# k of the next batch formed and spread earlier, and the normalised rows turned for the gate by transposing transfers

### What is the reference?

```python
q, k, v = heads(layernorm(x) @ wq + bq), heads(ctx @ wk + bk), heads(ctx @ wv + bv)
attn = softmax(q @ k.T / sqrt(16) + neg) * group_prob
x1 = x + (attn @ v) @ wo + bo
xt = layernorm(x1)
probs = softmax(xt @ gate_w + gate_b)      # top 2 of 32, weights normalised
y[t] = sum_k w_k * (gelu(xt[t] @ w1[e_k] + b1[e_k]) @ w2[e_k] + b2[e_k])   # at most C rows an expert
out = x1 + y
```

### What was edited?

In the step of batch a, TensorE forms k ahead of the product with v of unit -2 instead of behind it; ScalarE and VectorE split k earlier, and SyncE issues the eight spreading transfers ahead of the residual's load and the store of x1. The eight TensorE transposes of the normalised rows and ScalarE's copy out of PSUM are gone. In their place SyncE issues two transposing transfers a batch, SBUF to SBUF, at the end of its step; x2T has two buffers. The output product now waits for PSUM bank c to be read by VectorE (cs_done) and no longer for the copy.

```diff
@@ -196,7 +196,7 @@
         xn2 = sb("xn2", [P, TT, D])
         rows = sb("rows", [P, 2, TT, RW])
         rows16 = rows[:, :, :, :].bitcast(F16)
-        x2T = sb("x2T", [P, TT, 4, P], F16)
+        x2T = sb("x2T", [P, 2, TT, 4, P], F16)
         lg = sb("lg", [P, TT, E])
         top = sb("top", [P, TT, 8])
         topi = sb("topi", [P, TT, 8], U32)
@@ -266,7 +266,7 @@
         stat2_done, mv2_done, ve2_done, rs2_done, xn2_done = (sem("stat2_done"), sem("mv2_done"), sem("ve2_done"),
                                                               sem("rs2_done"), sem("xn2_done"))
         row_hi_done, row_lo_done = sem("row_hi_done"), sem("row_lo_done")
-        x2T_done, x2T_copied, gate_done = sem("x2T_done"), sem("x2T_copied"), sem("gate_done")
+        x2T_turned, gate_done = [sem(f"x2T_turned{i}") for i in range(2)], sem("gate_done")
         lg_done, top_done, topi_done = sem("lg_done"), sem("top_done"), sem("topi_done")
         edl_done, oh_done, first_done = sem("edl_done"), sem("oh_done"), sem("first_done")
         count_done, cs_done, pos_done, seen_done = sem("count_done"), sem("cs_done"), sem("pos_done"), sem("seen_done")
@@ -359,6 +359,13 @@
                     if after(UNITS * (b.n - 1)):
                         sp.wait_ge(mult_done, UNITS * (b.n - 1))
                     sp.dma_start(gp[:, b.par, :, :], gp_d[b.n]).then_inc(gp_loaded[b.par], 16)
+                if s.exists():
+                    sp.wait_ge(k_lo_done, s.n + 1)
+                    if after(UNITS * (s.n - 1)):
+                        sp.wait_ge(s_done, UNITS * (s.n - 1))
+                    for h in range(HC):
+                        sp.dma_start(kblk[DH * h:DH * h + DH, s.par, :, :, SK * (h % HB):SK * (h % HB) + SK],
+                                     kc[DH * h:DH * h + DH, :, :, :]).then_inc(k_spread[s.par], 16)
                 c = s.back(2)
                 if c.exists():
                     if after(c.n - 1):
@@ -368,13 +375,14 @@
                 if c.exists():
                     sp.wait_ge(x1_done, c.n + 1)
                     sp.dma_start(o_d[c.n], x1[:, c.par, :, :]).then_inc(x1_stored[c.par], 16)
-                if s.exists():
-                    sp.wait_ge(k_lo_done, s.n + 1)
-                    if after(UNITS * (s.n - 1)):
-                        sp.wait_ge(s_done, UNITS * (s.n - 1))
-                    for h in range(HC):
-                        sp.dma_start(kblk[DH * h:DH * h + DH, s.par, :, :, SK * (h % HB):SK * (h % HB) + SK],
-                                     kc[DH * h:DH * h + DH, :, :, :]).then_inc(k_spread[s.par], 16)
+                c = s.back(3)
+                if c.exists():
+                    sp.wait_ge(row_hi_done, c.n + 1)
+                    sp.wait_ge(row_lo_done, c.n + 1)
+                    if after(c.n - 1):
+                        sp.wait_ge(gate_done, c.n - 1)
+                    for t in range(TT):
+                        sp.dma_start_transpose(out=x2T[:, c.par, t, :, :], in_=rows16[:, c.par, t, 0:2 * D]).then_inc(x2T_turned[c.par], 16)
 
             steps(sp, one_step)
@@ -584,12 +592,6 @@
                         act.wait_ge(proj_done, c.n)
                     act.activation(aT_hi[:, :, :, :].rearrange("p t c q -> p (t c q)"), ps_b[:, :], ACT.Copy).then_inc(aT_hi_done, 1)
                 probs_copy(b, -2)
-                if d.exists():
-                    act.wait_ge(x2T_done, d.n + 1)
-                    if after(d.n):
-                        act.wait_ge(gate_done, d.n)
-                    act.activation(x2T[:, :, :, :].rearrange("p t k q -> p (t k q)"), ps_c[:, :].bitcast(F16),
-                                   ACT.Copy).then_inc(x2T_copied, 1)
                 if b.exists():
                     exp_unit(b, 0)
 
@@ -609,20 +611,21 @@
                     for t in range(TT):
                         ins = act.activation(xn[:, t, :], xin[:, a.par, t, :], ACT.Identity, bias=nb1[:, t:t + 1], scale=rs1[:, t:t + 1])
                     ins.then_inc(xn_done, 1)
-                if b.exists():
-                    exp_unit(b, 1)
-
-                fill_table(s, 2)
-                if a.exists():
-                    act.wait_ge(xnT_done, a.n + 1)
-                    if after(a.n):
-                        act.wait_ge(q_done, a.n)
-                    act.activation(xnT_hi[:, :, :].rearrange("p c s -> p (c s)"), ps_b[:, :], ACT.Copy).then_inc(xnT_hi_done, 1)
+                if a.exists():
                     act.wait_ge(k_done, a.n + 1)
                     if after(a.n):
                         act.wait_ge(k_spread[1 - a.par], 16 * HC * (a.pair + a.par))
                     act.activation(kc[:, :, 0, :], ps_a[:, 0:DC * SK].rearrange("p (c k) -> p c k", c=DC), ACT.Copy,
                                    scale=1.0 / WS).then_inc(k_hi_done, 1)
+                if b.exists():
+                    exp_unit(b, 1)
+
+                fill_table(s, 2)
+                if a.exists():
+                    act.wait_ge(xnT_done, a.n + 1)
+                    if after(a.n):
+                        act.wait_ge(q_done, a.n)
+                    act.activation(xnT_hi[:, :, :].rearrange("p c s -> p (c s)"), ps_b[:, :], ACT.Copy).then_inc(xnT_hi_done, 1)
                 probs_copy(b, 0)
                 if b.exists():
                     exp_unit(b, 2)
@@ -787,8 +790,8 @@
                 probs_v(b, -3)
                 if c.exists():
                     pe.wait_ge(aT_lo_done, c.n + 1)
-                    if d.exists():
-                        pe.wait_ge(x2T_copied, d.n + 1)
+                    if d.exists() and after(d.n):
+                        pe.wait_ge(cs_done, d.n)
                     for t in range(TT):
                         po = ps_c[:, D * t:D * t + D]
                         for k in range(DC):
@@ -803,20 +806,19 @@
                         ins = pe.transpose(ps_a[:, SK * k:SK * k + SK], ctx_in[:, a.par, P * k:P * k + P], cst[0:SK, C_ID:C_ID + SK])
                     ins.then_inc(ctxT_done, 1)
                 if d.exists():
-                    pe.wait_ge(x2T_copied, d.n + 1)
+                    pe.wait_ge(x2T_turned[d.par], 16 * TT * (d.pair + 1))
                     if c.exists():
                         pe.wait_ge(aT_lo_done, c.n + 1)
                     for t in range(TT):
                         po = ps_b[:, E * t:E * t + E]
                         for k in range(DC):
-                            three(po, x2T[:, t, k, :], x2T[:, t, 2 + k, :], g_hi[:, k, :], g_lo[:, k, :], k == 0, False)
+                            three(po, x2T[:, d.par, t, k, :], x2T[:, d.par, t, 2 + k, :], g_hi[:, k, :], g_lo[:, k, :], k == 0, False)
                         ins = pe.matmul(po, c16[:, 3, :], brow16[:, B_G:B_G + E], start=False, stop=True)
                     ins.then_inc(gate_done, 1)
 
                 probs_T(b, -1)
                 if b.exists():
                     scores(b, 1)
-                probs_v(b, -2)
                 if a.exists():
                     pe.wait_ge(cT_lo_done, a.n + 1)
                     for m in range(DC):
@@ -826,6 +828,8 @@
                         ins = pe.matmul(ps_a[:, SK * m:SK * m + SK], brow16[:, B_K + P * m:B_K + P * m + P], c16[:, 3, 0:SK],
                                         start=False, stop=True)
                     ins.then_inc(k_done, 1)
+                probs_v(b, -2)
+                if a.exists():
                     pe.wait_ge(xn_done, a.n + 1)
                     if c.exists():
                         pe.wait_ge(aT_lo_done, c.n + 1)
@@ -887,17 +891,6 @@
                         bv = brow16[:, B_V:B_V + D].rearrange("p (c n) -> p c n", c=DC)[:, :, DH * H0[n]:DH * H0[n] + VW]
                         ins = pe.matmul(po, c16[:, 3, :], bv, start=False, stop=True)
                     ins.then_inc(v_done, 1)
-                if c.exists():
-                    pe.wait_ge(row_hi_done, c.n + 1)
-                    pe.wait_ge(row_lo_done, c.n + 1)
-                    pe.wait_ge(x1_done, c.n + 1)
-                    if d.exists():
-                        pe.wait_ge(cs_done, d.n + 1)
-                    for t in range(TT):
-                        for k in range(4):
-                            ins = pe.transpose(ps_c[:, :].bitcast(F16)[:, P * (4 * t + k):P * (4 * t + k + 1)],
-                                               rows16[:, c.par, t, P * k:P * k + P], c16[:, 0, :])
-                    ins.then_inc(x2T_done, 1)
 
             steps(pe, one_step)
 
@@ -1062,21 +1055,25 @@
                 aggregate_x(a)
 
                 sums(b, 0)
+                if a.exists():
+                    dve.wait_ge(cT_hi_done, a.n + 1)
+                    for k in range(DC):
+                        ins = dve.tensor_tensor(cT_lo[:, k, :, :], bcast(ps_a[:, SK * k:SK * k + SK], 1, 3), cT_hi[:, k, :, :], ALU.subtract)
+                    ins.then_inc(cT_lo_done, 1)
                 if d.exists():
                     dve.wait_ge(gate_done, d.n + 1)
                     if after(d.n):
```

(24 more changed lines are left out.)

### Where does the old version spend its time?

One profiled execution on the slowest core, in us unless ns is written; L12 is line 12 of the kernel. 1 busy time (PEld: TensorE's weight loads), 2 busy tenths in 40 slices (PEclk: granted clock), 3 DMA queues, 4 the chain that ended last, 5 costly groups with the idle time before them and its releaser, 6 DMA issues.

```text
span 3024.2 us, 71858 instructions
## 1 busy us (share of the span) xinstructions
PE 2878.1 (95%) x26306; PEld 2212.0 (73%) x26306; DVE 2052.7 (68%) x5399; ACT 1764.0 (58%) x4355; POOL 1465.4 (48%) x1867
## 2 busy tenths in 40 slices
PE   5789999999999999959999999999999999999998
PEld 3677888888888888837767676767777676767676
DVE  4567888888888888856565656566665656566664
ACT  3568888888888888844444444444444444444443
POOL 2356666666666666643434243433434342434333
PEclk8789999999999999979999999999999999999999
DMA  8762323222222222234545444554545454445542
GB/s 285 270 227 84 86 89 89 86 82 83 82 77 79 77 75 76 70 88 83 108 81 106 85 94 92 98 95 83 104 84 109 80 100 92 93 94 96 97 79 30
DMA packets 429762, 301.54 MB, mean 100 GB/s; under 512 B 267862, under 2 KB 368504, under 8 KB 429412
## 3 DMA queue, kind: packets, MB, share of 16 engines
q1 hardware_dynamic: 349460, 186.08, 23.9%
q0 software_dynamic: 57856, 67.12, 13.4%
q10 hardware_dynamic: 22096, 43.75, 4.0%
HBM read 122.24 MB, written 134.74 MB: 85 GB/s over the span
## 4 chain that ended last, share of the span: by engine, by line
PE 79%; DVE 5%; SPq 5%; ACT 4%; issue 3%; DMA 3%; POOL 0%; ACTq 0%; DVEq 0%; POOLq 0%
PE ps_s L719 9%; PE ps_s L721 8%; PE ps_s L720 8%; PE ps_t L721 6%; PE ps_t L719 6%; PE ps_t L720 6%; PE ps_s L750 5%; SPq L376 5%; PE ps_s L746 4%; PE ps_v L777 4%; ACT sb_ex L547 3%; DVE sb_mn L992 3%; PE ps_v L719 3%; PE ps_v L721 3%; PE ps_v L720 3%
## 5 line engine op out<-in xcount | busy, mean ns | idle before, releaser
L671 ACT ACTIVATE sb_g<-ps_s,sb_b1e 128x512 f32<-128x512 f32 (+1 forms) x768 | 458.5, 601 | 360.5 <-PE ps_s L721 355.3
L515 POOL TENSOR_TENSOR sb_spare<-sb_spare 1x1 f32<-1x1 f32 x320 | 177.8, 556 | 977.1 <-ACT sb_y L681 976.5
L547 ACT ACTIVATE sb_ex<-ps_s,sb_mn 128x77 f32<-128x77 f32 x2048 | 469.4, 341 | 163.1 <-DVE sb_mn L992 163.1
L719 PE MATMUL ps_s<-sb_xT,sb_w_hi 128*128 128x512 f16 (+1 forms) x1536 | 519.3, 338 | 26.6 <-DMA sb_xT<-slot_table 16.0
L516 POOL DMA_INDIRECT out_x<-sb_y,sb_toki x320 | 500.9, 1565 | 59.4 <-issue 59.4
L720 PE MATMUL ps_s<-sb_xT,sb_w_hi 128*128 128x512 f16 (+1 forms) x1536 | 517.6, 337 | 0.0
L721 PE MATMUL ps_s<-sb_xT,sb_w_lo 128*128 128x512 f16 (+1 forms) x1536 | 517.6, 337 | 0.0
L681 ACT ACTIVATE sb_y<-sb_z,sb_eww 128x256 f32<-128x256 f32 x320 | 162.5, 508 | 589.9 <-DVE sb_z L1215 589.9
L1204 DVE TENSOR_TENSOR sb_h_lo<-sb_g,sb_h_hi 128x512 f16<-128x512 f32 (+1 forms) x768 | 450.6, 587 | 26.4
L435 POOL TENSOR_TENSOR sb_pg<-sb_ex,sb_gp 128x616 f32<-128x616 f32 x256 | 355.3, 1388 | 174.5 <-ACT sb_ex L547 171.6
L720 PE MATMUL ps_t<-sb_w_lo,sb_h_hi 128*128 128x256 f16 x1536 | 418.7, 273 | 0.0
(11 more groups left out here) (173 smaller groups left out, 6675.3 us busy)
## 6 DMA issues: line engine op xcount, KB each, us to landing
slot_table<-sb_h_lo ACTq DMA_DIRECT2D x20, 2072.0 KB, 9.2
sb_w1st<-in_w SPq DMA_DIRECT2D x32, 1024.0 KB, 5.6
sb_w2st<-in_w SPq DMA_DIRECT2D x32, 1024.0 KB, 5.4
sb_xin<-in_x SPq DMA_DIRECT2D x64, 256.0 KB
sb_res<-in_x SPq DMA_DIRECT2D x64, 256.0 KB, 3.3
out_x<-sb_x SPq DMA_DIRECT2D x64, 256.0 KB, 2.2
sb_kblk<-sb_kc SPq DMA_DIRECT2D x512, 9.6 KB, 1.9
out_x<-sb_y,sb_toki POOLq DMA_INDIRECT x320, 3.9
```

The source lines that it names most:

```text
L547: ins = act.activation(ex[:, j % 2, SK * h:SK * h + SK], ps_s[:, h // HB, SK * (h % HB):SK * (h % HB) + SK], ACT.Exp, bias=mn[:, j % 2, h: ...
L671: act.activation(g32[:, f % 2, 0:n], up_bank(f)[:, 0:n], ACT.Gelu, bias=b1e[:, par, f:f + 1], scale=1.0 / WS).then_inc(gelu_done, 1)
L719: pe.matmul(o, a_hi, b_hi, start=first, stop=False)
```

### How fast was the old version?

| | before |
|---|---|
| time, median of 3 (range) | 3024.1 us (3021.37 to 3024.73) |
| the profiled execution's own time | 3025.95 us |
| its span | 3024.2 us |
| TensorE (PE) busy | 2878.1 us (95%) |
| VectorE (DVE) busy | 2052.7 us (68%) |
| ScalarE (ACT) busy | 1764.0 us (58%) |
| GpSimd (POOL) busy | 1465.4 us (48%) |
| mean granted TensorE clock | 0.98 |
| attention, 700 to 900 us: PE / DVE / ACT / POOL busy | 193.41 / 163.19 / 167.79 / 134.74 us, clock 1.00 |
| experts, 1400 to 1600 us: PE / DVE / ACT / POOL busy | 198.69 / 126.20 / 88.34 / 73.84 us, clock 1.00 |
| ScalarE's copy of the turned rows (line 591), 700 to 1100 us | 21 of them, 1017 ns each |

### Did it help?

Faster: a run takes 1.2% less time than it did.

The changed kernel took 2985.55 us (2985.36 to 2988.47, four runs) against 3024.41 us before on the same chip: a ratio of 0.9876, with a 95% interval from 0.986 to 0.9891, or 38.9 us less. The forecast was 2986 us.

A forecast was written before the change was run, and what follows sets the result against it. TensorE was taken to bound the attention stage. Transposes of 0.44 us plus waits of 0.14 us make 0.58 us a step, times 64 batches 37 us less: 2986 us, range 2960 to 3035.

The forecast's parts named there:

- TensorE bounds the attention stage, and eight transposes cost it 0.44 us a step: Attention stage: TensorE is busy 193.41 of 200 us, and the eight transposes removed per batch lie on its path, 0.44 us.
- 0.44 us of transposes and 0.14 us of waits add up: Attention steps: removed transposes and the first scores' vanished waits on the spread save 0.58 us a step, 37 us in all.
- Every step is like those from 700 to 1100 us: All 64 batches: each was counted at the same 0.58 us saving, its wait part being 3.0 us over 21 steps.
- ScalarE's copy of 1.02 us helps little: ScalarE, attention stage: losing a copy of 1.02 us helps little, since ScalarE itself often waits.
- The two transfers land about 811.5, barely in time for a gate at 812.0: Gate early in the next step: 0.8 us issue each, second landing about 811.5, so no wait or a short one.
- the estimate of 0.8 us for the issue of 128 rows: SyncE's transposing transfers: each issue takes 0.8 us, so the second begins about 807.6.
- The way to the other side: Gate: second transfer lands at 813.4 or later, 0.5 us net lost per step, about 3056 us; chance of slower 0.22.

### Why was the prediction right, and where its sum was not?

**The main cause.** The kernel is 38.9 us faster above all because k is formed and spread some 4 us earlier against the first scores (11.2 instead of 7.0 us ahead of them), which takes its eight transfers off the critical path; that alone gave 25 us (2998.87 against 3024.13 us). Only with it does TensorE's shorter step count: the transfers in place of the transposes gave another 13 us on top (2985.55 us), but by themselves none (3022.92 us, ratio 0.9993). Both parts had been nearly critical at once. In 48 steps of the kernel before (12 to 60), the last spreading transfer landed 1.3 us after its issue had ended in most of the steps where the landing is recorded, and up to 2.8 us after it in others, while in a quiet step the first scores came 1.9 us after that end. So they had some 0.6 us to spare, and 18 of the 48 steps were longer than a quiet one. With the transposes gone and the spread in its old place, the scores of a quiet step came 1.45 us after that end, with hardly anything to spare, and 31 of the 48 steps were longer than a quiet one.

**The total, 2986 us against 2985.55 us, was right,** and so was what moves it in steady steps. That it is right to half a microsecond is luck: errors in three stretches cancelled.

- *TensorE bounds the attention stage, and eight transposes cost it 0.44 us a step.* Right to the hundredth: the undisturbed step went from 18.87 to 18.91 us down to 18.43 to 18.47 us. Putting the transposes back beside the transfers cost 17.0 us in 48 steps.
- *0.44 us of transposes and 0.14 us of waits add up, 0.58 us in each of 64 steps, 37 us.* In the 48 steady steps nearly so: 21.1 us for the transposes and 8.4 us for the waits on the spread (0.17 us a step), less 4.6 us (0.10 us a step) of short disturbances that the changed kernel has and that the sum had put at nothing, are the measured 24.9 us, where 48 times 0.58 us are 27.8 us. The sum holds for the two parts together only. It must not be read as 28 us for the transfers and 9 us for the early k: with the transfers alone the matmuls' waits on the spread from 700 to 1100 us grew from 3.0 to 9.5 us and nothing was gained, and the early k alone gave 25 us.
- *Every step is like those from 700 to 1100 us.* This is where the sum was mis-sized. Twelve times 0.58 us are 7.0 us, and the first twelve steps gave 11.2 us in the changed kernel and 17.1 us with the early k alone. There, while ScalarE's queue fills the table in DRAM, a step takes up to 27.85 us before the change and TensorE waits up to 5.7 us for one spread. At the other end, the last gate waits 7.28 us for its transfers with no other work left, and the end of the pipeline came out 1.1 us longer: the last four steps and the end gave 1.3 us, where four times 0.58 us are 2.3 us.
- *ScalarE's copy of 1.02 us helps little.* Right: a copy of that shape put back cost 2.2 us in all.
- *The two transfers land about 811.5, barely in time for a gate at 812.0.* Right in the outcome: the waits at the gate on TensorE's matmuls come to 2.5 us between 200 and 1100 us in the profile of the changed kernel. The estimate of 0.8 us for the issue of 128 rows was too low, it is 1.26 us, and in a step where the gate waited the second landed 4.21 us after its issue began. That is 5.5 us after the rows were ready, where the estimate had 4.9 us.
- *The way to the other side, nothing of a late landing is made up.* It did not come about, but it is real: a third transfer ahead of the gate made the kernel 76.6 us slower, 3062.1 us, where the prediction had put such a case at 3056 us.

What made the first twelve steps quicker is only in part shown. These are windows of three profiled executions from 160 to 200 us, where the first steps differ much (length, then busy time of PE, PEld, DVE, ACT and POOL, granted clock, DMA share, GB/s). The kernel before:

```profile
160.00:200.00 40.00, 32.29 (x308) 26.18 (x304) 21.38 (x67) 21.09 (x66) 19.29 (x28) 0.79 0.82 275
```

The early k alone:

```profile
160.00:200.00 40.00, 37.79 (x422) 31.39 (x423) 30.01 (x97) 30.22 (x98) 22.12 (x35) 0.96 0.89 288
```

The changed kernel:

```profile
160.00:200.00 40.00, 36.69 (x327) 29.22 (x327) 24.06 (x72) 22.42 (x73) 18.73 (x27) 0.76 0.95 274
```

TensorE did 422 matmuls there with the early k alone and 308 before. Part of that is the shorter wait: over the stretch from 40 to 220 us, TensorE's matmuls waited 26.9 us for the spread in the kernel before and 21.0 us with the early k alone. The granted clock, 0.96 instead of 0.79, is another part: TensorE was at 1.2 GHz instead of 2.4 for more of the 40 us in the kernel before. The changed kernel waited nearly as little for the spread, 22.7 us, but its granted clock from 40 to 220 us was 0.83, close to the 0.82 before and not the 0.89 with the early k alone. With the transposes put back beside the transfers it waited 22.1 us at 0.91, and step 12 began 7.4 us sooner than in the changed kernel. So what the changed kernel lacks of the 17.1 us goes along with the clock. TensorE's busy time alone does not tell the clock: it was busy for 36.69 of the 40 us at 0.76 and for 32.29 of them at 0.79. How the 17.1 us divide between wait and clock, and what set the clock, stays open. So does whether the new order on the engines has a share in them beside the lead of the transfers, since no run separated the two there.

Two rules of the Trainium skill bear on this. "DMA: Bandwidth & Descriptors", Rules for kernel authors, says to issue a transfer early and to wait on its semaphore late, so that the fixed cost overlaps with compute. The runs agree: with some 4 us more lead of the spread the waits on it are gone from 200 us on, and the kernel took 25 us less. "VectorE: DVE Perf Modes", The three transpose paths, lists 390 ns for a 128x128 bf16 transpose by TensorE and 1309 ns by a transposing transfer, and the page's Rules for kernel authors prefer TensorE where PSUM will do. As latency the trace agrees in direction, with 1.26 us of issue and a landing of 4.21 us for one 128x512 transfer. But eight pipelined transposes held TensorE for 0.44 us, and since TensorE was the bound, the slower path was the better one by 13 us once the spread was early.

### What carries over to other kernels?

Before work is taken off the bounding engine, look at what lands just as that engine arrives: a transfer whose wait is only 0.14 us a step may have little to spare in every step (0.6 us here), and then it swallows most of the gain, as it did with 0.44 us here. Move such a transfer earlier first, and see what stands behind it in the same issuing queue. Price a wait in each stretch of the run by itself: in the profiled execution 17 of the early k's 25 us came from twelve start-up steps.

### What did the runs show that was not expected?

- A delay in SyncE's queue is passed on to what stands behind it. Holding eight small transfers back by some 4 us, in a kernel whose engines kept their order, cost 134.7 us: besides the waits on these eight (10.3 us from 700 to 1100 us), the transfers behind them were late for the gate (23.1 us).
- The issue of a transposing transfer from SBUF to SBUF took 1.23 us at least and 1.26 us in the median for 128 rows of 512 float16 values, about as much as the 1.23 us in the median for the expert stage's 256 rows from DRAM; 512 rows took 1.55 us or more. So 128 rows from SBUF were not cheaper to issue than 256 from DRAM.
- With the transposes put back, and so more work on TensorE, the start was quicker: step 12 began at 278.99 us, against 286.37 us in the changed kernel, in one profiled execution of each. The granted clock from 40 to 220 us was 0.91 there and 0.83 in the changed kernel. What made it so was not shown.
